# Inverse degree rows by way of an HBM scratch tensor, with a new order of loads and of steps

### What is the reference?

```python
def hypergraph_conv(x, adj, W, b):
    H = (adj != 0).astype(x.dtype)
    w = adj.reshape(N, -1)[:, :C]
    xw = jnp.einsum('ncd,hd->nch', x, W)
    Dn = jnp.einsum('nce,ne->nc', H, w)
    Dn = jnp.where(Dn > 0, 1.0 / Dn, 0.0)
    Be = H.sum(axis=1)
    Be = jnp.where(Be > 0, 1.0 / Be, 0.0)
    m = Be[:, :, None] * jnp.einsum('nce,nch->neh', H, xw)
    out = Dn[:, :, None] * jnp.einsum('nce,neh->nch', H, m)
    return out + b
...
h = jnp.maximum(_layernorm(x), 0.0)
x = x + _L0_gnn_ref(h, adj, nodemask, Wqk, Wv)            # linear attention, softmax over the nodes
h = jnp.maximum(_layernorm(x), 0.0)
x = x + _L1_gnn_ref(h, adj, Wq, bq, Wk, bk, Wv, bv)       # attention with weights adj * exp(scores)
h = jnp.maximum(_layernorm(x), 0.0)
x = x + _L2_gnn_ref(h, adj, w, a)                         # additive attention: tanh, leaky, exp, times adj
h = jnp.maximum(_layernorm(x), 0.0)
# _L3_gnn_ref: conv to 512, relu, layer norm, conv to 256, residual
x = x + _L3_gnn_ref(h, adj, W1, b1, gamma, beta, W2, b2)
```

### Which lines change?

Each pair's `Dn` (128 partitions x 2) is stored to a scratch tensor `degree_rows` in HBM by one DMA and read back by a second one, broadcast to all 128 partitions, into a new SBUF tensor `Drow` (128 x 256). `scaleG` reads `Drow` in place of PSUM. `turn_D` is gone, eight transpositions in all. The two DMAs of a pair stand in the list of the SyncE queue, each behind a wait: for `deg`, and for the store. SyncE gets a list of its own: `wqk1` now stands ahead of `cols` and `adjT.0`, `w32` and `w31` are moved ahead, and `w2` and `adj` are issued behind the waits of `degrees.0` and `degree_rows.0`. The lists of all other engines are written anew: on TensorE `m1` and `vecs` come before `turn0.0` and `gather0.0`, `gram.0` comes earlier, on VectorE `deg` comes earlier and `wa` (which reads `w2`) later.

```diff
 
 
 ORDER = {
+    "sync": """
+        wqk0 x_a x_b wqk1 x.1 cols adjT.0 adjT.1 wv0 x.2 adjT.2 mask_rows x.3 w32 adjT.3 wv1 rows w31
+        degrees.0 w2 degree_rows.0 adj degrees.1 degree_rows.1 degrees.2 degree_rows.2 degrees.3 degree_rows.3
+    """,
     "tensor": """
-        m0 turn0.0 gather0.0 vecs m1 project0_a.0 turn0.1 gather0.1 project0_b.0 project0_a.1 turn_w.0
-        project0_b.1 turn0.2 turn_soft.0 gather0.2 turn0.3 gather0.3 turn_w.1 project0_a.2 project0_b.2
-        turn_soft.1 project0_a.3 turn_w.2 turn1.0 gram.0 project0_b.3 gram.1 turn_soft.2 mix1.0 values1a.0
-        turn1.1 turn_w.3 scores1.0 values1b.0 values1a.1 mix1.1 turn_soft.3 average1.0 gram.2 turn1.2
-        scores1.1 values1b.1 bw2 mix1.2 turn2.0 values1a.2 average1.1 scores1.2 values1b.2 turn1.3 hidden2.0
-        gram.3 turn_s.0 average1.2 turn2.1 mix1.3 values1a.3 average2.0 scores1.3 values1b.3 turn2.2 turn_D.0
-        hidden2.1 average1.3 turn_s.1 hidden2.2 gather.0 average2.1 turn_s.2 turn2.3 first_0.0 first_1.0
-        turn_D.1 hidden2.3 average2.2 turn_s.3 second_b.0 turn_D.2 gather.1 second_a.0 average2.3 first_1.1
-        gather.2 turn_sq.0 turn_D.3 first_0.1 first_0.2 gather.3 first_1.2 second_b.1 second_a.1 first_0.3
-        turn_sq.1 first_1.3 second_a.2 turn_sq.2 scatter_a.0 scatter_b.0 second_b.2 second_a.3 turn_sq.3
-        scatter_a.1 second_b.3 scatter_b.1 scatter_b.2 scatter_a.2 scatter_a.3 scatter_b.3
+        m0 m1 vecs turn0.0 gather0.0 turn0.1 gather0.1 project0_a.0 project0_b.0 project0_a.1 turn_w.0
+        project0_b.1 turn0.2 turn_soft.0 gather0.2 turn_w.1 turn0.3 gram.0 gather0.3 project0_a.2 turn_soft.1
+        project0_b.2 project0_b.3 turn1.0 turn_w.2 project0_a.3 gram.1 mix1.0 turn_soft.2 turn_w.3 turn1.1
+        values1a.0 scores1.0 values1b.0 mix1.1 turn_soft.3 values1a.1 average1.0 gram.2 turn1.2 values1b.1
+        scores1.1 bw2 mix1.2 values1a.2 turn2.0 values1b.2 average1.1 scores1.2 hidden2.0 turn1.3 turn_s.0
+        gram.3 average1.2 values1a.3 mix1.3 average2.0 turn2.1 scores1.3 values1b.3 turn2.2 hidden2.1
+        average1.3 turn_s.1 hidden2.2 gather.0 average2.1 turn_s.2 turn2.3 first_1.0 first_0.0 hidden2.3
+        average2.2 turn_s.3 second_a.0 gather.1 second_b.0 average2.3 first_0.1 gather.2 turn_sq.0 first_1.1
+        first_1.2 first_0.2 gather.3 second_b.1 second_a.1 first_1.3 turn_sq.1 first_0.3 second_a.2
+        scatter_b.0 turn_sq.2 second_b.2 scatter_a.0 second_a.3 turn_sq.3 scatter_a.1 second_b.3 scatter_a.2
+        scatter_b.1 scatter_b.2 scatter_a.3 scatter_b.3
     """,
     "vector": """
-        stats0.0 aggr0.0 eps0.0 neg0.0 has.0 lo_m0 lo0.0 stats0.1 aggr0.1 eps0.1 has.1 neg0.1 stats0.2 binv.0
-        aggr0.2 eps0.2 binv.1 stats0.3 lo0.1 aggr0.3 eps0.3 neg0.2 w0_b.0 w0_a.0 lo_m1 neg0.3 wrow.0 w0_a.1
-        out_vecs prow.0 wa soft.0 x1.0 w0_b.1 lo0.2 stats1.0 aggr1.0 wrow.1 eps1.0 lo0.3 prow.1 shift1.0
-        w0_a.2 w0_b.2 soft.1 x1.1 stats1.1 wrow.2 aggr1.1 eps1.1 prow.2 lo1.0 w0_b.3 w0_a.3 shift1.1 soft.2
-        x1.2 stats1.2 has.2 wrow.3 aggr1.2 lo1.1 prow.3 binv.2 eps1.2 has.3 p1.0 shift1.2 soft.3 x1.3 x2.0
-        stats2.0 aggr2.0 lo1.2 stats1.3 neg2.0 eps2.0 aggr1.3 eps1.3 p1.1 deg.0 binv.3 shift1.3 out_bw2 lo2.0
-        x2.1 stats2.1 aggr2.1 p1.2 neg2.1 eps2.1 s2.0 lo1.3 asum leaky.0 x2.2 a2.0 stats2.2 lo2.1 aggr2.2
-        neg2.2 eps2.2 x3.0 stats3.0 aggr3.0 p1.3 eps3.0 neg3.0 scaleG.0 s2.1 lo2.2 x2.3 leaky.1 stats2.3
-        aggr2.3 a2.1 neg2.3 s2.2 deg.1 eps2.3 lo3.0 x3.1 leaky.2 stats3.1 lo2.3 deg.2 aggr3.1 a2.2 eps3.1
-        lo_h_0.0 neg3.1 scaleG.1 s2.3 lo_h_1.0 x3.2 leaky.3 stats3.2 aggr3.2 a2.3 scaleG.2 neg3.2 eps3.2 lo3.1
-        deg.3 x3.3 stats3.3 aggr3.3 eps3.3 scaleG.3 neg3.3 lo3.2 var_h_a.0 lo_h_1.1 var_h_b.0 lo_h_0.1 lo3.3
-        lo_h_0.2 z_a.0 z_b.0 lo_h_1.2 var_h_b.1 var_h_a.1 lo_h_0.3 z_b.1 lo_h_1.3 out_a.0 var_h_a.2 z_a.1
-        out_b.0 var_h_b.2 var_h_a.3 z_b.2 out_a.1 z_a.2 var_h_b.3 out_b.1 z_a.3 z_b.3 out_b.2 out_a.2 out_a.3
-        out_b.3
+        stats0.0 aggr0.0 eps0.0 neg0.0 stats0.1 aggr0.1 neg0.1 eps0.1 has.0 lo_m0 has.1 lo0.0 stats0.2 lo0.1
+        stats0.3 aggr0.2 aggr0.3 neg0.2 neg0.3 eps0.2 binv.0 w0_a.0 w0_b.0 eps0.3 out_vecs binv.1 wrow.0 lo_m1
+        prow.0 w0_a.1 w0_b.1 soft.0 x1.0 lo0.2 stats1.0 wrow.1 aggr1.0 has.2 eps1.0 prow.1 lo0.3 w0_a.2 deg.0
+        soft.1 shift1.0 x1.1 w0_b.2 stats1.1 aggr1.1 wrow.2 eps1.1 lo1.0 shift1.1 w0_a.3 w0_b.3 prow.2 wa
+        soft.2 x1.2 wrow.3 lo1.1 stats1.2 aggr1.2 eps1.2 prow.3 deg.1 p1.0 shift1.2 binv.2 soft.3 has.3 x1.3
+        stats1.3 x2.0 lo1.2 stats2.0 aggr2.0 neg2.0 p1.1 aggr1.3 binv.3 eps1.3 out_bw2 shift1.3 asum lo2.0
+        eps2.0 x2.1 stats2.1 s2.0 p1.2 aggr2.1 scaleG.0 lo1.3 leaky.0 neg2.1 x2.2 a2.0 eps2.1 stats2.2 aggr2.2
+        neg2.2 x3.0 lo2.1 stats3.0 aggr3.0 eps2.2 eps3.0 neg3.0 p1.3 deg.2 s2.1 lo2.2 x2.3 leaky.1 stats2.3
+        s2.2 scaleG.1 a2.1 aggr2.3 neg2.3 eps2.3 lo3.0 x3.1 leaky.2 deg.3 stats3.1 lo2.3 aggr3.1 neg3.1 eps3.1
+        a2.2 lo_h_1.0 s2.3 lo_h_0.0 x3.2 scaleG.2 leaky.3 stats3.2 aggr3.2 neg3.2 scaleG.3 eps3.2 a2.3 lo3.1
+        x3.3 stats3.3 aggr3.3 neg3.3 eps3.3 lo3.2 var_h_a.0 lo_h_0.1 lo_h_1.1 var_h_b.0 lo3.3 lo_h_1.2
+        lo_h_0.2 z_b.0 var_h_b.1 var_h_a.1 lo_h_1.3 z_a.0 lo_h_0.3 var_h_a.2 out_b.0 var_h_b.2 z_a.1 out_a.0
+        z_b.1 var_h_a.3 z_b.2 out_a.1 z_a.2 var_h_b.3 z_a.3 out_a.2 z_b.3 out_b.1 out_b.2 out_a.3 out_b.3
     """,
...
@@ -179,6 +182,7 @@
         bhas = [sb(f"bhas_{s}", [P, PAIR, P + 1]) for s in range(2)]
         G = each("G", [P, PAIR, P + 1])
         Gr = each("Gr", [P, PAIR, P])
+        Drow = each("Drow", [P, P, PAIR])
         hidden_hi = [sb(f"hidden_hi_{s}", [P, K, PAIR, P], F32R) for s in range(2)]
         hidden_lo = [sb(f"hidden_lo_{s}", [P, K, PAIR, P], F32R) for s in range(2)]
         squares = [sb(f"squares_{s}", [P, K, PAIR, P]) for s in range(2)]
@@ -217,6 +221,7 @@
 
         s_ln = [sem(f"s_ln_{g}") for g in range(NG)]
         s_neg = [sem(f"s_minus_mean_{g}") for g in range(NG)]
+        s_Dout, s_Drow = sem("s_degrees_in_dram"), sem("s_degree_rows_loaded")
         s_mr, s_Gr, s_scaledH = sem("s_mask_rstd"), sem("s_G_rstd"), sem("s_h3_scaled")
         s_lnh = [[sem(f"s_lnh_{g}_{b}") for b in range(PAIR)] for g in range(NG)]
         s_h = [sem(f"s_h{i}") for i in range(4)]
@@ -238,44 +243,57 @@
                                     "a2_made", "Ay_mm", "ratio_made", "asum_made"))
         s_has, s_binv, s_bhas, s_G_mm, s_G, s_Dn = (
             sem(f"s_{n}") for n in ("has_made", "binv_made", "bhas_made", "G_mm", "G_out", "Dn_made"))
-        s_agg_mm, s_xb, s_xbh, s_Drow_mm, s_GD, s_sqsum, s_sq_mm = (
-            sem(f"s_{n}") for n in ("agg_mm", "xb_made", "xbh_made", "Drow_mm", "G_scaled", "squares_summed", "squares_mm"))
+        s_agg_mm, s_xb, s_xbh, s_GD, s_sqsum, s_sq_mm = (
+            sem(f"s_{n}") for n in ("agg_mm", "xb_made", "xbh_made", "G_scaled", "squares_summed", "squares_mm"))
 
         s_O1_mm, s_relu, s_hid_hi, s_hid_lo, s_sq = (
             [sem(f"s_{n}_{h}") for h in range(2)] for n in ("O1_mm", "relu_made", "hidden_hi", "hidden_lo", "squares_made"))
         s_z_mm, s_z, s_Gz_mm, s_out = ([sem(f"s_{n}_{b}") for b in range(PAIR)] for n in ("z_mm", "z_out", "Gz_mm", "out_made"))
 
+        drows = nc.dram_tensor("degree_rows", (NG, P, PAIR), F32, kind="Internal").ap()
+
         block = ctx.enter_context(nc.Block())
 
 
         @block.sync
         def _(sp):
-            def x_pair(g):
-                sp.dma_start(XA[g][:, :, :], x[g]).then_inc(s_x[g], 16)
-
-            def adjT_pair(g):
-                sp.dma_start(adjT[g][:, :, :], adjT_in[g]).then_inc(s_adjT[g], 16)
-
-            sp.dma_start(raw[0][:, :], wqk0_in).then_inc(s_wqk0, 16)
-            sp.dma_start(XA[0][:, 0, :], x[0][:, 0, :]).then_inc(s_x[0], 16)
-            sp.dma_start(XA[0][:, 1, :], x[0][:, 1, :]).then_inc(s_x0b, 16)
-            sp.dma_start(cols[:, :], cols_in).then_inc(s_cols, 16)
-            adjT_pair(0)
-            sp.dma_start(raw[1][:, :], wqk1_in).then_inc(s_wqk1, 16)
-            sp.dma_start(wv0[:, :, :], wv0_in).then_inc(s_wv0, 16)
-            x_pair(1)
-            adjT_pair(1)
-            x_pair(2)
-            adjT_pair(2)
-            sp.dma_start(mask_rows[:, :, :], mask_rows_in).then_inc(s_mrows, 16)
-            x_pair(3)
-            adjT_pair(3)
-            sp.dma_start(wv1[:, :, 0:D], wv1_in).then_inc(s_wv1, 16)
-            sp.dma_start(rows[:, :], rows_in.broadcast_to([P, rows_in.shape[1]])).then_inc(s_rows, 16)
-            sp.dma_start(w2[:, :, 0:D], w2_in).then_inc(s_w2, 16)
-            sp.dma_start(adj[:, :, :, :], adj_in).then_inc(s_adj, 16)
-            sp.dma_start(raw[3][:, :], w32_in.rearrange("p k d -> p (k d)")).then_inc(s_w32, 16)
-            sp.dma_start(raw[2][:, :], w31_in.rearrange("p c h -> p (c h)")).then_inc(s_w31, 16)
+            for step, g in program("sync"):
+                if step == "x" and g > 0:
```

(67 more changed lines are left out.)

### What did one profiled run look like?

The page is one execution under the profiler, slowest core; times in us unless marked ns, Lnnn a source line. Parts: engine busy times, 40 slices in busy tenths (PEclk is TensorE's granted clock), DMA queues, the critical chain, the costliest instruction groups (busy, mean ns, idle before and its releaser), DMA issues.

```text
span 103.5 us, 2262 instructions; the slowest of 8 cores (102.4 to 103.5 us)
## 1 busy us (share of the span) xinstructions
PE 97.0 (94%) x656; PEld 87.8 (85%) x656; DVE 83.1 (80%) x385; ACT 72.5 (70%) x181; POOL 69.7 (67%) x91
## 2 busy tenths in 40 slices
PE   6996799999999999999999999999999999999960
PEld 6974778767788999999999997998999999999920
DVE  0153398999889998999999999999989728878990
ACT  4034537488546858999985899999999999990000
POOL 4043273938997979599799611948694998779720
PEclk9999999999999999999999999999999999999998
DMA  2888999830000000000000000000000000000225
GB/s 35 289 226 238 322 341 186 274 160 24 0 0 3 0 3 0 10 0 0 0 0 6 0 0 0 0 0 3 6 0 3 0 0 0 6 0 13 89 101 203
DMA packets 3583, 6.57 MB, mean 64 GB/s; under 512 B 498, under 2 KB 1778, under 8 KB 3572
## 3 DMA queue, kind: packets, MB, share of 16 engines
q1 hardware_dynamic: 3572, 6.44, 20.5%
HBM read 5.39 MB, written 1.05 MB: 62 GB/s over the span
## 4 chain that ended last, share of the span: by engine, by line
PE 76%; DVE 9%; DMA 8%; issue 2%; SPq 2%; DVEq 0%
PE psum L855 68%; DMA raw<-in_wqk_dram 8%; PE psum L851 7%; DVE XA L662 1%; DVE H L657 1%; DVE XA L796 1%; DVE wrow L746 1%; PE psum L989 1%; DVE stats L596 1%; DVE hT L730 0%; DVE var L648 0%; DVE hT L645 0%; DVE m_lo L672 0%; SPq L257 0%; SPq L262 0%
## 5 line engine op out<-in xcount | busy, mean ns | idle before, releaser
L309 POOL TENSOR_TENSOR rstd<-var,minus_half 128x2 f32<-128x2 f32 x16 | 11.5, 723 | 12.4 <-DVE var L609 12.2
L628 DVE TENSOR_TENSOR hT_lo<-psum,hT_hi 128x512 fp32r<-128x512 f32 x16 | 10.8, 676 | 2.4 <-ACT hT_hi L580 2.3
L431 ACT ACTIVATE H<-XA,nmr 128x256 f32<-128x256 f32 x16 | 7.2, 500 | 6.9 <-DVE nmr L615 6.9
L441 ACT ACTIVATE hT_hi<-psum 128x512 fp32r<-128x512 f32 x12 | 7.2, 598 | 4.6 <-PE psum L851 4.6
L855 PE MATMUL psum<-pw_lo,hidden_hi 128*128 128x258 f32 x32 | 9.6, 300 | 0.1
L855 PE MATMUL psum<-hT_lo,pw_hi 128*128 128x256 f32 x32 | 9.5, 298 | 0.0
L855 PE MATMUL psum<-pw_hi,hidden_lo 128*128 128x258 f32 x32 | 9.1, 283 | 0.0
L855 PE MATMUL psum<-pw_hi,hidden_hi 128*128 128x258 f32 x32 | 9.0, 282 | 0.0
L855 PE MATMUL psum<-hT_hi,pw_lo 128*128 128x256 f32 x32 | 9.0, 280 | 0.0
L855 PE MATMUL psum<-hT_hi,pw_hi 128*128 128x256 f32 x32 | 8.9, 279 | 0.0
L855 PE MATMUL psum<-vy,eb 128*128 128x257 f32 x32 | 8.6, 390 | 0.1
(11 more groups left out here) (169 smaller groups left out, 364.0 us busy)
## 6 DMA issues: line engine op xcount, KB each, us to landing
raw<-in_w_dram SPq DMA_DIRECT2D x2, 512.0 KB, 11.7
out_dram<-XA SPq DMA_DIRECT2D x4, 256.0 KB, 2.1
XA<-in_x_dram SPq DMA_DIRECT2D x3, 256.0 KB, 8.4
raw<-in_wqk_dram SPq DMA_DIRECT2D x1, 513.0 KB, 7.8
raw<-in_wqk_dram SPq DMA_DIRECT2D x1, 512.0 KB, 3.8
adjT<-in_adjT_dram SPq DMA_DIRECT2D x4, 128.0 KB, 7.7
wv<-in_wv_dram SPq DMA_DIRECT2D x2, 256.0 KB, 7.8
adj<-in_adj_dram SPq DMA_DIRECT2D x1, 512.0 KB, 11.0
```

The lines of the kernel that those rows point to most:

```text
L309: gp.tensor_tensor(rstd[g][:, :], var[g][:, :], minus_half[:, :], ALU.pow).then_inc(s_ln[g], 1)
L431: last = sc.activation(H[g][:, b, :], X[l][g][:, b, :], ACT.Relu, bias=nmr[g][:, b:b + 1])
L441: sc.activation(hT_hi[g][:, :, :, :], quarters(g, A), ACT.Copy).then_inc(s_hi[l], 1)
L628: v.tensor_tensor(hT_lo[g][:, :, :, :].rearrange("p c b n -> p (c b n)"), flat(g, A), hT_hi[g][:, :, :, :].bitcast(F32).rearrange("p c b n ...
```

### How long did it take before?

| | |
|---|---|
| time, median of 3 runs | 107.39 us (106.25 to 110.54) |
| profiled execution, its own time | 105.61 us |
| its span on the slowest core | 103.5 us (cores: 102.4 to 103.5) |
| granted TensorE clock, mean of each core | 0.992 to 1.000 |
| PE busy | 97.0 us, 94%, 656 matmuls and transpositions |
| DVE, ACT, POOL busy | 83.1 us, 72.5 us, 69.7 us |
| HBM read, written | 5.39 MB, 1.05 MB |
| the chain that ended last, by engine | PE 76%, DVE 9%, DMA 8%, issue 2% |
| DMA share in the stretches 5 to 10, 10 to 15, 15 to 20, 20 to 25 us | 0.86, 1.02, 0.97, 0.32 |

### What was predicted before the run?

PE, 94% busy, was taken as the bound. Transpositions removed (-0.9), longer idling at the head (+0.6) and a vanished wait at 21.80 us (-0.2) gave -0.5 us from about 106.7: 106.2 us, range 104.2 to 108.4 us.

### What happened to the run time?

New time over old: 1.202, so slower.

The changed kernel takes 127.02 us (median of 6 runs, 125.8 to 128.17) against 107.27 us before (6 runs beside it): 1.202 times as long, 95% interval 1.188 to 1.217. The profiled execution took 125.80 us.

A forecast was written before the change was run, and what follows sets the result against it.

The forecast's parts named there:

- The row is made by two DMAs on a queue that is nearly empty, with tens of microseconds until scaleG needs it; this costs nothing on the path.: Making each pair's row of inverse degrees: two DMAs on a nearly empty queue, long before scaleG needs it; no cost.
- the strongest way to a slower kernel: wqk1 still lands at 10.8 us (+1.6); late w2 and adj hold up wa, VectorE and PE 1.5 us: about 108.7 us.
- Eight transpositions hold PE for 0.9 us.: Between about 25 and 95 us, where PE is the limit: removing four pairs at 0.22 us each saves 0.9 us.
- PE idles 2 us in place of 1.4 us at the head, since `turn0.0` and `gather0.0` now stand behind `m1`.: Before the first projection: wqk1 lands 1 us earlier, near 9.8 us, but work that filled 7.8 to 10 us waits; 0.6 us lost.

### Why was the prediction wrong?

The forecast was 106.2 us in a range of 104.2 to 108.4 us; the kernel took 127.02 us.

**The main cause.** The store of the inverse degrees writes 128 pieces of 8 bytes side by side into 1 KB of HBM. In the changed kernel it took 2.9 to 8.6 us to complete for pairs 0 to 2, and up to 11.8 us behind a load, while the 256 KB stores of the output landed in 2.3 us. With the same 8-byte pieces laid 512 bytes apart (and the rows loaded from an input) it completed in 1.4 to 2.9 us and the kernel took 107.64 us, 1.021 of the kernel before; with 512 bytes per partition stored it completed in 1.5 to 3.1 us and the kernel took 108.64 us, with every wait and list left as it was. The new lists with no rows and no DMAs for them took 108.79 us, so with a fast store the way through HBM adds nothing that shows. Two things in the changed lists stood behind the slow store: `w2`, 256 KB, queued right behind it and landing after up to 11.3 us in place of 3.0 to 4.1 us, which stopped TensorE for 6 us; and the rows of pairs 2 and 3, which stopped it for 11 us. Behind each stop TensorE worked for a few microseconds at a mean clock of 0.63 and 0.52 of 2.4 GHz on the slowest core, about 2 us lost each time.

**Step by step.**

- "The row is made by two DMAs on a queue that is nearly empty, with tens of microseconds until scaleG needs it; this costs nothing on the path." This is the step that failed, in both halves. The store was priced at nothing without a row that shows a store of this form; the only stores in the trace before are those of the output, in packets of 2 KB. And the time until it was needed was assumed from the position of the old steps, not read from the new lists. In the changed list `deg.2` was done at 67 us and `deg.3` at 74 us, `scaleG.3` stood ahead of a step that TensorE needed near 83 us, and SyncE handles the four DMAs of two pairs one behind the other: 8.6 + 11.8 + 4.3 = 25 us. With `w2` and `adj` put ahead of the stores, so that only this stop was left, the kernel took 119.26 us, 1.121 of the kernel before.
- "`w2` and `adj` behind the wait for the first degrees hold up VectorE and PE by another 1.5 us", said as the strongest way to a slower kernel, at 108.7 us in all. The path was the right one (`w2`, `wa`, VectorE, TensorE), its size and its reason were not: 6.0 us of stop and about 2 us of clock on the slowest core; putting the two loads ahead brought the ratio from 1.202 to 1.121. It was not the late issue (28.4 us) that cost but the landing 11.2 us after it: with the store fast, the same late issue cost nothing that shows.
- "Eight transpositions hold PE for 0.9 us." This term was too large. Taking them out of the kernel before changed the time by a ratio of 0.997 (0.992 to 1.003), which tells no gain, and the mean span of the cores at full clock went from 102.7 to 102.4 us: 0.3 us.
- "PE idles 2 us in place of 1.4 us at the head, since `turn0.0` and `gather0.0` now stand behind `m1`." The direction held and `wqk1` came when it was forecast (PE went on at 9.7 us on the slowest core, against an estimate of 9.8). The wait for `wqk1` there was 2.1 us, but over the cores it was 1.1 to 3.8 us, and the slowest core sets the time. What the sum also lacked is the clock: with the new lists and no rows at all the kernel took 1.019 of the kernel before (1.007 to 1.032), and its slowest core had waited 3.0 us for `wqk1` and then worked at a mean clock of 0.57 and 0.75 until 20 us, with a span of 106.7 us, while a core that waited 1.9 us kept its clock and had 103.3 us. Another waited 2.8 us, kept its clock too and had 105.9 us, so the clock is only a part of it, and how the 2% divide is not shown.
- Clock in general: the prediction took the clock of 1.00 for granted. That held in the kernel before, with PE 94% busy. In the changed kernel both long stops were paid twice, and in the head some cores lost their clock behind a wait of 2 to 3 us and others did not.

**How the 21 us divide.** By the ratios, out of 106 us: about 2 us for the lists (1.019), 10.8 us for the second stop with its clock (1.121 less 1.019), 8.6 us for the first one (1.202 less 1.121). Each ratio is known to about 0.013, so each part to between 1 and 2 us.

**What the store waits for.** On core 2 of the changed kernel the DMA engines were idle from 69 to 76 us (a busy share of 0.00, after 0.08 from 68 to 69 us), and yet the load that waits for the store's semaphore was issued only at 75.96 us. The Trainium skill, "DMA: Bandwidth & Descriptors", Anatomy of one DMA, tells of DMAs issued from GpSimd that the semaphore fires only when the last byte is confirmed in the target memory, and that this "can cause a surprisingly long delay especially when the write target is HBM". The trace of this store, which is issued from SyncE, agrees: its 7 us pass after the engines have gone idle. The same page, Specifications, wants 512 bytes or more for line rate and says that smaller ones are read, modified and written. By size alone no cost shows here: 8-byte pieces 512 bytes apart completed in 1.4 to 2.9 us, no slower than pieces of 512 bytes, and only side by side did they take 3 to 9 us. Whether the reading and writing again of shared bytes is what makes them slow was not tested.

**What stays open.** Whether pieces in one stretch of HBM wait for each other within a core, or for the other seven cores' scratch as well. Core 6 of the profiled execution, with stores of 3.2 to 5.6 us, finished in 105.7 us and core 7 in 115.1 us, while all the others took 122 us and more. On three cores `w2` landed 10.3 to 11.3 us after its issue although the store ahead of it had completed within 4.6 us, so the hold-up outlasts the core's own store; a run on one core, or with the scratch of the cores moved apart, was not made. Nor was it tried how far apart is enough, or why the loads of the rows were slow too (4.2 to 12.9 us against 2.8 to 5.8 us). And no run separates the old head from the other new lists.

### What carries over to other kernels?

Before small numbers are sent through HBM, look at how they are laid out there: many short pieces side by side in one kilobyte took 3 to 9 us to store, and the 256 KB load behind them landed after 6.0 to 11.3 us; a pitch of 512 bytes or a wider piece made that 1.4 to 3.1 us and 3.0 to 4.1 us. A DMA taken as free because it is "off the path" needs two numbers: its own time to completion, with what stands ahead of it on an in-order queue, and the lead between its producer and its consumer in the new lists. And a load that others need is better not queued behind such a store: moving two loads ahead of it brought the ratio from 1.202 to 1.121.

### What was not expected of the hardware?

- 1 KB stored as 128 x 8 bytes into 1 KB of HBM: 2.9 to 8.6 us to completion for pairs 0 to 2. The same pieces 512 bytes apart: 1.4 to 2.9 us. 64 KB in pieces of 512 bytes: 1.5 to 3.1 us.
- A load issued right behind such a store lands late, and not only until the store has completed: `w2`, 256 KB, 6.0 to 11.3 us against 3.0 to 4.1 us behind a fast store; on three cores 10.3 to 11.3 us with a store of 3.9 to 4.6 us.
- Two cores with the same program on the same chip ended 18 us apart (105.7 and 124.0 us). On the first one `w2` landed in 6.0 us, the stores took 3.2 to 5.6 us, and TensorE had stops of 0.2 and 0.7 us in place of 5.8 and 11.0 us.
- How long TensorE waited in the head did not by itself decide its clock: in one execution the cores that waited 3.0 and 2.2 us then worked at a mean of 0.57 and 0.71 from 10 to 15 us, and those that waited 2.8 and 2.6 us at 1.00.
